# Taking the mixed values of the last attention out of PSUM on VectorE instead of ScalarE

### What does this kernel compute?

```python
def _div_clamp_fp8(x, scale):
    y = jnp.clip(x.astype(jnp.float32) / scale, -FP8_MAX, FP8_MAX)
    y = y.astype(jnp.bfloat16).astype(jnp.float32)
    return _fp8_roundtrip(y)
...
    scores = jnp.einsum('bsghd,btgd->bghst', q, k) * scale
    p = jax.nn.softmax(scores, axis=-1)
    return jnp.einsum('bghst,btgd->bsghd', p, v)
...
    core = _gqa(q, k, v).reshape(b, s, nh * d)
    xout = _gqa(qx, kx, vx).reshape(b, s, nh * d)
    cat = jnp.concatenate([core, xout], axis=-1)
    catq = _div_clamp_fp8(cat, proj_smooth)
    return jnp.einsum('bsi,oi->bso', catq, wproj) * (proj_in_scale * proj_w_scale)
```

### Which lines change?

ScalarE's copy with a scale out of PSUM bank 6 is replaced by a VectorE `tensor_scalar` that multiplies by the same scale, takes the minimum with 448 and writes the same bf16 buffer. The clip of four heads, until now minimum and maximum in one pass on the bf16 buffer, keeps the maximum with -448 only. The new pass stands in VectorE's order after the reciprocals of the step and ahead of `finish`, the sums of squares and the maxima. VectorE and not ScalarE now signals `o_out`. In the biased attention the copy stays where it was.

```diff
                 def mixed_out(g):
 
                     act_e.wait_ge(s["o_ready"], g + 1)
-                    o = ps[6][:, 0:S]
-                    if f.fp8:
-                        if g >= 8:
-                            act_e.wait_ge(s["sum_ready"], g // 4 - 1)
-                        ins = act_e.activation(ob[g // 4 % 2][:, g % 4, :], o, ACT.Copy, scale=rcol(
-                            "smooth", g % HEADS + (HEADS if f.kinds[g // HEADS] == "cross" else 0)))
-                    else:
-                        if g >= 4:
-                            act_e.wait_ge(s["out_ready"], g - 3)
-                        ins = act_e.activation(o_feat[:, g % 4, :], o, ACT.Identity,
-                                               bias=col("bv", f.kv(g % HEADS)))
-                    ins.then_inc(s["o_out"], 1)
+                    if g >= 4:
+                        act_e.wait_ge(s["out_ready"], g - 3)
+                    act_e.activation(o_feat[:, g % 4, :], ps[6][:, 0:S], ACT.Identity,
+                                     bias=col("bv", f.kv(g % HEADS))).then_inc(s["o_out"], 1)
...
-                    for g in f.heads_at(t - f.probs_lag - 2):
+                    for g in f.heads_at(t - f.probs_lag - 2) if f.biased else ():
                         mixed_out(g)
...
+                def mixed(g):
+
+                    v.wait_ge(s["o_ready"], g + 1)
+                    smooth = rcol("smooth", g % HEADS + (HEADS if f.kinds[g // HEADS] == "cross" else 0))
+                    v.tensor_scalar(ob[g // 4 % 2][:, g % 4, :], ps[6][:, 0:S], smooth, FP8_MAX, ALU.mult, ALU.min)\
+                        .then_inc(s["o_out"], 1)
+
                 def round_step(q, step):
...
-                        rs.mark(v.tensor_scalar(o, o, FP8_MAX, -FP8_MAX, ALU.min, ALU.max))
+                        rs.mark(v.tensor_scalar(o, o, -FP8_MAX, None, ALU.max))
...
                     for g in f.heads_at(t - 1):
                         recips(g)
+                    for g in f.heads_at(t - f.probs_lag - 2) if f.fp8 else ():
+                        mixed(g)
                     for g in f.heads_at(t - f.out_lag - 1):
                         if g % HEADS == HEADS - 1:
                             finish(g // HEADS)
```

### What does the profiler show before the change?

One profiled execution on the slowest core, in us unless ns is written; L12 is line 12 of the kernel. 1 busy time (PEld: TensorE's weight loads), 2 busy tenths in 40 slices (PEclk: granted clock), 3 DMA queues, 4 the chain that ended last, 5 costly groups with the idle time before them and its releaser, 6 DMA issues.

```text
span 1329.1 us, 23540 instructions
## 1 busy us (share of the span) xinstructions
PE 1250.3 (94%) x7122; PEld 1047.7 (79%) x7122; DVE 966.7 (73%) x2457; ACT 812.7 (61%) x2055; POOL 671.1 (50%) x720
## 2 busy tenths in 40 slices
PE   6999999999899999999999899999998999999895
PEld 3556888887588888888986678888887888888785
DVE  7997665677686878664765778787778787876744
ACT  6965222233676767665644776776777877785353
POOL 1111555553343435353433576567677766755453
PEclk9999999999999999999999999999999999999898
DMA  6224455452331321328653990002311100042383
GB/s 241 87 96 131 145 171 176 135 155 74 133 109 44 123 75 65 125 76 318 207 179 119 322 321 2 1 1 64 127 39 50 33 33 33 33 149 87 101 313 111
DMA packets 90139, 159.62 MB, mean 120 GB/s; under 512 B 9324, under 2 KB 50953, under 8 KB 89515
## 3 DMA queue, kind: packets, MB, share of 16 engines
q1 hardware_dynamic: 82811, 144.55, 32.9%
q0 software_dynamic: 6640, 12.67, 2.9%
q10 hardware_dynamic: 576, 1.05, 0.2%
HBM read 103.86 MB, written 58.17 MB: 122 GB/s over the span
## 4 chain that ended last, share of the span: by engine, by line
PE 57%; DVE 16%; issue 9%; POOL 6%; DMA 5%; ACT 5%; SPq 1%; ACTq 0%; POOLq 0%; DVEq 0%
PE ps L1657 9%; PE ps L1799 8%; PE ps L1772 7%; PE ps L1750 6%; PE ps L1817 6%; PE ps L1671 4%; PE ps L1782 4%; POOL urs L1186 3%; PE ps L1761 3%; PE ps L1494 3%; PE ps L2037 3%; DVE usum L3359 2%; DMA rows_out<-tile_y,tile_to 2%; DVE uve L3360 1%; ACT probs L2554 1%
## 5 line engine op out<-in xcount | busy, mean ns | idle before, releaser
L1193 POOL TENSOR_TENSOR probs<-probs,prec 128x512 f32<-128x512 f32 x192 | 202.1, 1053 | 274.3 <-DVE prec L3395 274.2
L2554 ACT ACTIVATE probs<-ps,nmax 128x256 f32<-128x256 f32 x384 | 178.9, 472 | 183.1 <-DVE nmax L3388 120.2
L1772 PE MATMUL ps<-k_feat,q_feat 128*128 128x256 f32 x768 | 197.7, 380 | 1.3 <-ACT probs L2554 0.7
L1799 PE MATMUL ps<-probs_t,v_tok 128*128 128x256 f32 x768 | 197.7, 380 | 0.2 <-ACT ob L2573 0.2
L1186 POOL TENSOR_TENSOR urs<-uve,neg_half 128x4 f32<-128x4 f32 x136 | 137.6, 1012 | 42.3 <-DVE uve L3360 31.2
L1772 PEld LDWEIGHTS ps<-k_feat,q_feat 128*128 128x128 f32 x768 | 135.9, 190 | 15.8 <-issue 3.1
L1799 PEld LDWEIGHTS ps<-probs_t,v_tok 128*128 128x128 f32 x768 | 130.9, 190 | 10.4 <-ACT probs_t L2563 0.4
L1782 PE MATMUL ps<-ident,probs 128*128 128x128 f32 x768 | 116.4, 274 | 17.8 <-ACT probs_t L2563 16.1
L1782 PEld LDWEIGHTS ps<-ident,probs 128*128 128x128 f32 x768 | 91.8, 140 | 52.3 <-issue 25.6
L2563 ACT ACTIVATE probs_t<-ps 128x512 f32<-128x512 f32 x192 | 115.6, 602 | 2.1 <-PE ps L1782 2.1
L2453 ACT ACTIVATE gated<-ps 128x512 f32<-128x512 f32 x48 | 28.7, 598 | 137.8 <-PE ps L1657 137.8
(11 more groups left out here) (498 smaller groups left out, 3404.2 us busy)
## 6 DMA issues: line engine op xcount, KB each, us to landing
rows_in<-zero_rows SPq DMA_DIRECT2D x3, 5200.0 KB, 35.9
mid_more_w<-in_l2f_w SPq DMA_DIRECT2D x14, 768.0 KB, 6.8
tile_w<-in_l3f_w SPq DMA_DIRECT2D x21, 385.5 KB, 6.5
mid_rows<-mid_zero SPq DMA_DIRECT2D x6, 1040.0 KB, 5.4
w<-in_l1f_w SPq DMA_DIRECT2D x24, 256.0 KB, 4.9
spread_w<-we_dram SPq DMA_DIRECT2D x16, 384.0 KB, 3.6
mid_w<-in_l2f_w SPq DMA_DIRECT2D x8, 768.0 KB, 7.1
kv_cross<-kv_out SPq DMA_DIRECT2D x20, 256.0 KB, 2.0
```

The costliest lines, as they stand in the source:

```text
L1193: pool.tensor_tensor(p3, p3, spread(prec[g % 3][:, :], [P, TB, S]), ALU.mult)\
L1772: mm = pe.matmul(ps[g % 2][:, j * S:(j + 1) * S], q_feat[:, h, j * P:(j + 1) * P], k_feat[:, kv, :], start=True, stop=True)
L1799: mm = pe.matmul(ps[6][:, 0:S], v_tok[:, tb, kv * P:(kv + 1) * P], probs_t[g % 2][:, tb, :], start=tb == 0, stop=tb == TB - 1)
L2554: ins = act_e.activation(probs[g % 4][:, j, :], ps[g % 2][:, j * S:(j + 1) * S], ACT.Exp, bias=nmax[g % 3][:, j:j + 1], **kw, accum_out=ps ...
```

### What were the times without the change?

| | before |
|---|---|
| median of 3 runs | 1332.45 us (1332.38 to 1333.15) |
| span of the profiled execution | 1329.1 us |
| TensorE busy | 1250.3 us, 94% of the span |
| VectorE busy | 966.7 us, 73% |
| ScalarE busy | 812.7 us, 61% |
| GpSimd busy | 671.1 us, 50% |
| copies of mixed values (`ob<-ps`, ScalarE) | 128, from 743.9 to 1219.3 us |

### Faster or slower?

Change in run time: +1.5%.

The kernel takes 1353.31 us (median of 4 runs, 1351.57 to 1358.13) against 1332.8 us before, here the median of 4 runs too: a ratio of 1.0147 with a 95% interval of 1.0125 to 1.0168, 16.7 to 22.4 us more. The profiled execution's span grew from 1329.1 to 1349.8 us. Nearly all of that lies in the stage of the change: from the first to the last take-out of mixed values it was 743.9 to 1219.3 us, 475.4 us, and is now 745.3 to 1241.2 us, 495.9 us.

The account below looks back on a forecast made before the run. TensorE bounds the last attention, VectorE close behind. VectorE's pass adds 51 us, 31 hide in waits, 20 are too much, about 16 reach TensorE; ScalarE's relief counts nothing: 1348 us, between 1333 and 1362.

Parts of the forecast that it names:

- ScalarE's relief is worth nothing: Last attention, 760 to 1220 us: taking 124 copies of 491 ns, 60.9 us, off ScalarE was given no gain.
- The pass takes about 0.43 us: VectorE's new pass per head, estimated on a line between two measured operations: 0.43 us, 51 us for the window's 120 heads.
- Nothing comes back on VectorE: The clip that stays on VectorE keeps its size, so no time was counted back against the pass's 51 us.
- Some 20 us are too much for VectorE's chain: Of the pass's 51 us, about 31 hide in VectorE's waits of 23.4 and 7.2 us; some 20 us do not fit.
- Most of it reaches TensorE as a rate: About 16 of the 20 us reach TensorE; three steps between scores and turned probabilities buffer bursts, not a rate.
- 16 us of forecast loss: The part of VectorE's 20 us excess expected to reach TensorE in the last attention.
- The other side: Pass fits VectorE's gaps, ScalarE's copy no longer delays exponentials: about 1327 us; faster by over 0.2% had chance 0.12.

### Why was the prediction right in the number and wrong in the way?

The main cause of the measured loss of 20.5 us is a new tie; the load is the smaller part. TensorE's mix of a head may start only when the values of the head before have left the one PSUM bank. ScalarE did that promptly: TensorE waited 0.2 us for it in the whole stage. Now it stands in VectorE's order, behind rounding passes and a reciprocal that waits for exponentials; TensorE waited 19.5 us for it in 24 waits. In the kernel before, with ScalarE's copy kept, the tie without a load (a 139 ns reduction that waits for the mix and for which the next mix waits) cost a ratio of 1.0106 (1.0083 to 1.0128). An idle VectorE load of the pass's size without the tie cost 1.0028 (1.0008 to 1.0047). Both together cost 1.0169 (1.0145 to 1.0193), as the change did with 1.0147 (1.0125 to 1.0168). So with the load in place the tie is worth some 19 us of 22.5, and with the tie in place the load some 8.

Point by point:

- *ScalarE's relief is worth nothing.* Borne out as far as the runs go: tie and load together, with ScalarE still copying, took 1353.85 us, and the change, without the copy, 1353.31 us. The two differ in VectorE's read of PSUM as well, so the relief by itself was not measured.
- *The pass takes about 0.43 us.* It took 467 ns, so 56 us for 120 heads instead of the estimated 51.
- *Nothing comes back on VectorE.* It was said of the clip, whose median stayed at 418 ns, but the sum put the return at nothing for all of VectorE, and that was wrong. The 4-element pass behind the sum of squares fell from 41.3 to 18.6 us in 84 instructions, since the new pass lets GpSimd's division end first. Of VectorE's idle waits, those for GpSimd's root and for the exponentials stayed, as said (34.3 us, and 24.5 to 25.5).
- *Some 20 us are too much for VectorE's chain, as the pass fills 31 us of waits for scores and squares.* This failed: the sum had no room for the 22.7 us that came back. The wait for squares was used up (7.2 to 0.9 us), but VectorE still waits 20.0 us for TensorE's scores, 23.4 before. The same kind of load alone cost 4 us.
- *Most of it reaches TensorE as a rate that the steps between scores and turned probabilities do not buffer.* This is the step that failed in kind. The wait for turned probabilities did not grow (10.6 us before, 7.8 after). The loss came over the hand-off of the bank, which the prediction left out. That 16 us of forecast loss are near the measured 20.5 is a coincidence of two sums.
- *The other side, faster, as VectorE fits the pass into its gaps.* The pass nearly does fit: a load of its size without the tie cost 4 us. No run shows a gain, and the tie cost more than the load.

How the tie's two directions share the loss is not settled: the mix waits for VectorE's pass, and VectorE's pass waits for the mix. The mix's waits for VectorE are the larger in the change (19.5 us against 7.4 us the other way), but when TensorE's mix was moved 0.9 us later in its step, or VectorE's pass ahead of its rounding, the waits moved to VectorE (16.6 us and 35.1 us) and the kernel took 1348.37 and 1371.13 us. The tie alone and the load alone add up to about 18 us (14 and 4) of the 22.5 us that both cost together; the intervals leave open whether the rest is real. In the profiled executions the time from the first to the last take-out grew by 9.4 us with the tie alone, 4.2 with the load alone, 17.5 with both and 20.5 with the change. A second bank for the mix, which would loosen the tie itself, was not tried: all eight banks are in use in this stage.

### What carries over to other kernels?

Before moving a copy out of PSUM to an engine with idle time, ask not only whether its time fits but who waits for the copy, how soon, and what stands ahead of it in the new engine's order: one buffer between two engines that both run in order makes each wait for the other's bursts. Here, with one bank, the mix went from 0.2 to 19.5 us of waits when an engine with rounding passes ahead of the take-out emptied it. The Trainium skill (Perfetto Trace Analysis, section Matmuls) advises rotating independent matmul groups through different PSUM banks, so that taking out one overlaps the next group's matmuls; no run here shows what a second bank would give. Test load and tie apart: an idle instruction of the same length, with and without the semaphores, costs a few lines.

### What did the runs show of the hardware?

Adding 0.47 us of work ahead of a small VectorE instruction on SBUF made that instruction 0.27 us shorter on average (492 to 222 ns): in the step shown it ended 0.03 us after GpSimd's 1.04 us division of probabilities. An idle reduction of 445 ns in that place did nearly the same (243 ns); a pass of 215 ns there left it at 369 ns, a reduction of 139 ns at 431, and with the pass moved elsewhere it was long again (509 ns). The sum of squares just ahead of it took 668 to 678 ns on average in all of these runs. VectorE's `tensor_scalar` of 128x256 values from PSUM to bf16 takes 465 ns in the median, ScalarE's scaled copy of the same shape 491 ns; with 16 columns VectorE's pass still takes 215 ns.
